# Two moves in the order of one DMA queue: projection weights behind all of x, and expert rows behind the next expert's weights

**Profiler page.** One profiled execution on the slowest core, in us unless ns is written; L12 is line 12 of the kernel. 1 busy time (PEld: TensorE's weight loads), 2 busy tenths in 40 slices (PEclk: granted clock), 3 DMA queues, 4 the chain that ended last, 5 costly groups with the idle time before them and its releaser, 6 DMA issues.

```text
span 1761.9 us, 49742 instructions
## 1 busy us (share of the span) xinstructions
PE 1653.1 (94%) x19349; PEld 1187.6 (67%) x19353; DVE 983.6 (56%) x2079; ACT 988.4 (56%) x2043; POOL 831.9 (47%) x906
## 2 busy tenths in 40 slices
PE   7899999999999999999997998888889999999996
PEld 5444444555548999997776665555558999986664
DVE  6688898777762222225998675343442222227785
ACT  6666666767764444444554664554455444446664
POOL 7333687777763555552021103555553555542322
PEclk9999999999999999999998999999999999999999
DMA  9900002000016777773441100111112232323332
GB/s 318 409 4 2 17 29 94 29 26 29 26 37 199 232 231 234 230 216 91 131 117 49 46 3 22 36 35 38 34 35 75 84 95 85 98 66 97 98 98 68
DMA packets 172423, 170.05 MB, mean 97 GB/s; under 512 B 20800, under 2 KB 139584, under 8 KB 169248
## 3 DMA queue, kind: packets, MB, share of 16 engines
q1 hardware_dynamic: 151440, 128.76, 24.2%
q0 software_dynamic: 16832, 34.64, 5.7%
q10 hardware_dynamic: 3920, 3.46, 0.7%
HBM read 97.16 MB, written 69.63 MB: 95 GB/s over the span
## 4 chain that ended last, share of the span: by engine, by line
PE 81%; issue 6%; DVE 5%; POOL 4%; ACT 3%; DMA 1%; SPq 0%; another core or an unknown queue 0%; ACTq 0%; DVEq 0%; POOLq 0%
PE ps L1789 14%; PE ps L1780 13%; PE ps L1583 10%; PE ps L1739 5%; PE ps L1607 4%; PE ps L1743 4%; PE ps L1711 4%; PE ps L1674 4%; PE ps L1547 3%; PE ps L1828 3%; PE ps L1816 3%; PE ps L1720 3%; PE ps L1548 2%; ACT s_PX L854 2%; PE ps L1678 2%
## 5 line engine op out<-in xcount | busy, mean ns | idle before, releaser
L596 POOL DMA_INDIRECT xd<-s_XN,s_slots x256 | 251.7, 983 | 148.1 <-PE ps L1743 59.5
L788 ACT ACTIVATE s_S<-ps 128x512 f32<-128x512 f32 x384 | 209.8, 595 | 153.5 <-PE ps L1583 138.9
L1448 DVE TENSOR_TENSOR s_PP<-ps,s_S 128x1024 f32<-128x1024 f32 x192 | 234.6, 1222 | 91.8 <-PE ps L1583 55.0
L854 ACT ACTIVATE s_PX<-ps,s_scl 128x1024 f32<-128x1024 f32 x128 | 135.7, 1111 | 220.4 <-PE ps L1720 220.4
L1583 PE MATMUL ps<-s_QM,s_KK 32*128 32x512 f32 x1536 | 244.2, 644 | 5.6 <-ACT s_S L788 5.4
L1298 DVE TENSOR_REDUCE s_RS<-ps 128x8 f32<-128x1024 f32 x128 | 150.7, 1218 | 154.6 <-PE ps L1678 94.9
L613 POOL DMA_INDIRECT yd<-s_Y,s_to x142 | 136.4, 960 | 138.2 <-DVE s_to L1385 106.7
L869 ACT ACTIVATE s_HH<-ps,s_LG 128x256 f32<-128x256 f32 x284 | 123.3, 475 | 137.9 <-PE ps L1780 131.9
L629 POOL TENSOR_SCALAR_AFFINE_SELECT s_S<-s_S 128x1024 f32<-128x1024 f32 x128 | 140.8, 1100 | 125.6 <-ACT s_S L788 119.2
L613 POOL DMA_INDIRECT yd<-s_XN,s_to x128 | 122.9, 960 | 129.6 <-DVE s_to L1385 103.3
L869 ACT ACTIVATE s_XN<-ps,s_b1s 128x256 f32<-128x256 f32 x256 | 113.1, 474 | 126.3 <-PE ps L1780 120.2
(11 more groups left out here) (220 smaller groups left out, 3047.5 us busy)
## 6 DMA issues: line engine op xcount, KB each, us to landing
s_W<-in_up_w SPq DMA_DIRECT2D x71, 256.0 KB
s_W<-in_down_w SPq DMA_DIRECT2D x71, 256.0 KB
s_X<-xd SPq DMA_DIRECT2D x135, 132.0 KB
xd<-s_zero SPq DMA_DIRECT2D x16, 1056.0 KB, 18.1
s_YG<-yd SPq DMA_DIRECT2D x32, 256.0 KB, 3.6
s_XN<-yd SPq DMA_DIRECT2D x32, 256.0 KB, 3.8
yd<-s_zero SPq DMA_DIRECT2D x7, 1056.0 KB, 27.9
s_DBt<-in_down_b SPq DMA_DIRECT2D x71, 64.0 KB
```

The lines of the kernel that those rows point to most:

```text
L596: e.indirect_dma_start(out=xd, out_offset=bass.IndirectOffsetOnAxis(ap=m.slots[:, k, i:i + 1], axis=0), in_=m.XNp[:, i, 0:C + 1], in_offse ...
L788: e.mul(m.S1[u % 3][:, t * 512:(t + 1) * 512], m.PA[:, t * 512:(t + 1) * 512], 1.0 / 64.0).then_inc(s.ev1, 1)
L854: e.activation(m.PX[hp][:, 2 * half:2 * half + 2, :].rearrange("p r n -> p (r n)"), m.ps[:, (2 + 2 * half) * 512:(4 + 2 * half) * 512], AC ...
L1448: e.tensor_tensor(m.PP[u % 4][:], m.PB[u % 2], m.S1[u % 3][:], ALU.mult).then_inc(s.prod, 1)
```

**Starting point.**

- median of 3 runs: 1763.16 us (1761.07 to 1763.99)
- profiled execution: 1763.16 us, span 1761.9 us
- busy over the span: PE 94%, DVE 56%, ACT 56%, POOL 47%
- first expert stage, 560 to 700 us: PE busy 140.00 of 140.00 us, DMA busy 77% at 232 GB/s
- 0 to 10 us: PE busy 7.21 us, DMA 201 GB/s
- 20 to 30 us: PE busy 7.03, DVE 7.15, ACT 7.68, POOL 7.71 of 10 us

**Reference program.**

```python
def reference(...):
    xn = _layernorm(x)
    s = _L0_attn_ref(xn, ...)   # rotary q1,k1,q2,k2; pattern = (s1/D)*(s2/D), causal; y = pattern @ v; y @ Wout.T
    g = _silu(_L0_ffn_ref(xn, ...))  # 2 of 8 experts by sigmoid score, plus a shared expert
    x = x + s * g
    xn = _layernorm(x)
    s = _L1_attn_ref(xn, ...)   # 16 heads, softmax over a strided and local pattern
    g = _silu(_L1_ffn_ref(xn, ...))  # 2 of 8 experts, capacity 2048 rows each
    return x + s * g
```

**Change tried.** In the opening the loads of `W0` and `cs` are issued behind the eighth load of x, not behind the second. In the loop of expert rows the load of slice i+4 is issued behind the weights of slice i+4, where the load of slice i+5 was issued ahead of them. A row load waits for a buffer of the slice six earlier; a weight load waits for the results of the slice five earlier. For the second stage, which loads no weights in this loop, the sequence of loads is the same as before.

```diff
@@ def expert_rows(e, m, s, x, n):
     if n == 0:
         first_stage_loads(e, m, s)
-    load(4)
     for i in range(x.n):
-        if i + 5 < x.n:
-            load(i + 5)
         if n == 0 and 1 <= i < x.n - 4:
             expert_weights(e, m, s, i + 4)
+        if i + 4 < x.n:
+            load(i + 4)
     for k in range(4):
         e.wait_ge(Y[k], 32 * len(range(k, x.n, 4)))
 
@@ def sync_program(e, m, s):
     e.dma_start(m.VG[:, 0:P], a["w0"][:, 8 * P:9 * P]).then_inc(s.wv0, 16)
     for k in range(8):
         e.dma_start(m.XN[:, 8 * k:8 * k + 8, :], m.xv[:, 8 * k:8 * k + 8, :]).then_inc(s.x[k], 16)
-        if k == 1:
-            e.dma_start(m.W0, a["w0"][:, 0:8 * P].rearrange("c (m n) -> c m n", m=8)).then_inc(s.w0, 16)
-            e.dma_start(m.cs[:], a["c_cs"]).then_inc(s.w0, 16)
+    e.dma_start(m.W0, a["w0"][:, 0:8 * P].rearrange("c (m n) -> c m n", m=8)).then_inc(s.w0, 16)
+    e.dma_start(m.cs[:], a["c_cs"]).then_inc(s.w0, 16)
     e.wait_ge(s.zero_ready, 1)
```

**Forecast.** The prediction took TensorE alone to set the first expert stage's pace, and TensorE, VectorE and ScalarE behind x loads the opening's. It summed 1763.2 + 1.3 (opening) + 0 (expert stage) = 1764.5 us, range 1761 to 1773.

**Effect.** New time over old: 1.0069, so slower.

The changed kernel takes 1774.51 us (median of 6, 1772.08 to 1776.64) against 1763.56 us (median of 6, 1755.51 to 1766.39): a ratio of 1.0069, 95% interval 1.0048 to 1.0092. It is about 11 us slower. Its profiled execution took 1770.08 us, the shortest of its times, so the traces differ by less than the medians.

A forecast was written before the change was run, and what follows sets the result against it.

The forecast's parts named there:

- mostly fit, with about 1 us to spare: First expert stage: row loads issued 4.6 us ahead of use, about 3.1 us needed per slice, so 0 us lost.
- The strongest way to slower: First expert stage: row loads land late, 67 turns cost 0.15 us each, about 1774 us; slower overall had chance 0.30.
- The opening: "+1.3 us": Opening: later W0 and cs delay the first projection to 22.2 us, values to near 23.3 us; 1.3 us lost.
- The second expert stage keeps its order.: Second expert stage: its order of loads stays as before; no time was added for it.
- The sum: Whole kernel: 1763.2 us plus 1.3 us from the opening and 0 us from the expert stage, 1764.5 us.

**Why the prediction was wrong.**

**Main cause.** The change made the kernel 0.69% slower, and the row loads of the first expert stage are the reason for most of it. With their order alone changed the kernel was 0.54% slower (interval 0.35 to 0.73%), about 9 us; with the opening alone changed it was 0.14% slower (0.00 to 0.29%), about 2 us. In the changed kernel's trace the stage takes 276.02 us against 267.24 us. About 18 of its 67 later transposes wait for rows that have just landed; the eight such loads in the chain that ended last took 4.2 to 5.4 us from issue to landing.

**The row loads "mostly fit, with about 1 us to spare": 0 us.** This is the step that failed. Each row load was to be issued behind the weights of its own slice, 4.6 us ahead of its use instead of 12.1. The prediction set 3.1 us of transfer, 0.7 MB at the stage's mean of 232 GB/s, against the 4.6 us, and let one typical load stand for all 67. The typical load does fit. In the changed kernel's trace the last packet of a row load starts 3.3 us after the issue and the lead is 4.6 us, both in the median, and where the chain shows the landing it came 0.4 to 0.6 us behind that packet. The term put at nothing is the spread. In the slowest tenth the last packet starts 4.2 us or more after the issue, and leads are as short as 3.2 us, so about 18 transposes were late. TensorE takes a slice each 3.73 us with no idle time, so every late load is lost for good and no early one pays it back: with the order of row loads alone changed, what its turns (TensorE's work on one slice) took over 3.73 us adds up to 8.4 us, and the stage lost 8.5 us.

The trace of the kernel before had both signs. There the slowest tenth of the row loads has its last packet at 4.2 us or more too, hidden by leads of about 12 us. And the lead was read from one slice; the next one has its row load at 608.61 us and would need it at 612.87 us, 4.26 us.

The Trainium skill, "DMA: Bandwidth & Descriptors", section "Anatomy of one DMA — SWDGE (gpsimd) path", splits a DMA's time into a fixed part, mostly the wait for the write receipt, and a part by bytes. That section speaks of GpSimd's path. For the row loads here, issued by SyncE, a fixed part shows as well, but not mostly behind the last byte: with the rows issued ahead of their slice's weights the first packet of a load starts 1.0 us after the issue (median), and 0.4 to 0.6 us lie between the start of the last packet and the landing.

**The strongest way to slower: row loads land late, "about 1774 us".** This named what happened, and 1774.5 us came out. That the totals agree is luck. It was priced as 67 turns of 0.15 us, a figure with no row behind it; the runs show about 18 turns of 0.5 us. It had been given too small a chance: a spare of 1 us between two rough numbers was no reason to count 0. The stated range ended at 1773 us, below this rival's own time.

**What makes a row load late.** Two orders with full weights cost nothing. With the row load issued one slice earlier than in the change, still behind weights, the ratio was 1.0000 (0.9988 to 1.0012); with it released at the same point but issued ahead of the weights, 0.9997 (0.9983 to 1.0010), at 6.3 us from issue to use. With a quarter of the weight bytes ahead of it (a kernel that leaves out the rest of the weights, run once) the stage lost 2.9 us instead of 8.5. So loads were late only where they stood behind their slice's weights and had a lead of about 4.6 us, and with fewer bytes ahead fewer of them were late. A load ahead of the weights leaves earlier and also lands sooner, its last packet 2.3 us after the issue and not 3.3 (medians); the two were not taken apart.

What tells the late ones from the others is most often a 16 KB packet that the profile calls "instruction", 2.2 to 2.9 us ahead of the transposes: 14 of the 15 turns that were over 0.1 us too long with the rows' order alone changed have one (of the 52 others, one), and all 7 with a quarter of the weight bytes. The changed kernel has 10 of 15, so other traffic counts too. The kernel before has 15 such packets in the stage and no late rows. No run moved these packets, so their part is likely and not shown.

The Trainium skill, "DMA: Bandwidth & Descriptors", section "Queues, rings and completion order", says that on each DMA engine descriptors are consumed in ring order. The traces agree: a row load's first packet starts 1.7 us after its issue behind full weights, 1.1 us behind a quarter of them, and 1.0 us with the rows ahead of them (medians).

**The opening: "+1.3 us".** The late load of `W0` and `cs` was to hold up the first projection and so the values. That mechanism was right and its size too small. The first projection was to start at 22.2 us and started at 22.71 us. The missed part is TensorE's clock. It idled 4.58 us, and then ran with a granted clock of 0.52 from 20 to 25 us: 16 value products took 3.21 us instead of 2.12. Attention started 3.67 us late. With TensorE kept at work by products of zeros in that wait, the way from the first projection to attention took 30.63 us; with the opening alone changed and TensorE idle it took 32.69 us. So 2.1 us of the delay is the clock. Attention then started at 52.99 us, and at 51.52 to 52.58 us in four kernels with the old opening, so what is left is near the 1.3 us of the sum. The Trainium skill, "TensorE: Matmul & The Clock Gate", section "What's actually happening", says that the array's clock is halved when the engine has been idle; this trace agrees (0.52 granted behind the idle time, 1.00 in the same stretch before). Some of the delay comes back: the kernel before drops to 0.50 from 55 to 60 us where the changed one holds 1.00, and the first expert stage starts only 2.02 us late. How much really comes back is not sharp: in four kernels with the old opening the stage starts anywhere from 531.37 to 533.54 us. The opening changed alone cost about 2 us of the whole.

**"The second expert stage keeps its order."** The loads there have the same sequence, and TensorE waits for no rows in it in any trace.

**The sum.** Of the measured 11 us about 9 come from rows and 2 from the opening. The profiled executions differ by 6.9 us of span, though the changed kernel is 10.80 us behind when the first expert stage ends. The changed kernel's trace has a slightly higher granted clock in the following stretch, 0.97 against 0.96 from 810 to 1330 us; its profiled time lies 4.4 us under its median.

**What to carry to other kernels.**

Where one engine runs without a gap, compare the lead of each load with the time from its issue to its landing, including what stands ahead of it in the queue, and take the longest such time, not bytes over mean rate. The median is not enough either: on a fully busy engine the slowest tenth of the loads costs its full delay. A load that is small and needed soon goes ahead of large ones needed later; here either that, or one slice more of lead, removed the whole 9 us. When a wait is made longer on TensorE, price the clock behind it as well.

**What the runs showed of the hardware.**

A row load of 132 KB, issued behind 576 KB of weights and bias with DMA 75% busy, took 4.16 to 5.41 us from issue to landing where it set the pace. Of all such loads the last packet starts 3.3 us after the issue in the median and 4.2 us or more in the slowest tenth; issued ahead of the weights, 2.3 us in the median.

Most of the late loads had a 16 KB packet of the kind "instruction" in their way, which takes about 0.95 us; 15 or 16 such packets run in the first expert stage of each kernel. This is seen together, not shown as a cause.

An idle time of 4.58 us on TensorE was followed by a granted clock of 0.52 from 20 to 25 us. With 3.60 us of products of zeros in its place the granted clock was 1.00 there, and the two projection pairs behind them took 0.70 and 0.59 us instead of 1.22 and 1.06.

The same kernel took 1763.56 us in one set of runs and 1745.78 us in another, 1.0% apart, so only ratios within one set tell of a change this small.
